# Query and key parts stored once, in order of use, and an opening in another order, in a 4-layer transformer on 8 cores

## The chip, the cores and the metric

The kernel runs on the 8 cores of one Trainium2 chip. Each core takes one half of one of the 4 batch elements: it computes the outputs of 256 of the 512 tokens, and what the other 256 tokens contribute to attention it computes as well, for itself. No core waits for another. The time is that of the slowest core, in device microseconds (us).

## The reference

Input x is 4 x 512 x 288, with one condition vector of 288 per batch element. Four blocks follow one another:

- **L0**: modulated attention with 16 heads of width 18, then a mixture of 4 experts (top 2, MLP 288 to 1152 to 288).
- **L1**: a rotation. U is the Q factor of a 288 x 64 matrix P, R is the matrix exponential of a skew matrix made from the condition, and x becomes x + (x U R - x U) U^T.
- **L2**: modulated attention in which each head's query and key are normalised (mean taken off, divided by the deviation), then a gelu MLP.
- **L3**: modulated attention and a gelu MLP.

```
mod = silu(c) @ w_mod + b_mod          # shift, scale, gate, twice
h   = ln(x) * (1 + scale) + shift
q, k, v = heads(h @ w_qkv + b_qkv)
x   = x + gate * (softmax(q k^T / sqrt(18)) v @ w_proj + b_proj)
x   = x + gate2 * mlp(ln(x) * (1 + scale2) + shift2)
```

In the code the attention layers are numbered l = 0, 1, 2 (L0, L2 and L3 of the reference).

## The kernel before, in words

Every product that must be exact to float32 is made of two rounded halves: `h_high` and `h_low` for the tokens, `wqkv_h` and `wqkv_l` for weights, and each projection runs high x high, low x high and high x low (L438 to L442). Attention scores do the same in one product: the contraction has 18 x 3 = 54 rows (`KM`), filled as q = (high, low, high) and k = (high, high, low), so that one matmul gives all three terms. Two further rows (54 and 55) carry the negated row maximum against rows of ones in `kT`.

To bring the heads into this form the program goes through DRAM, here called **the bounce**. TensorE projects queries and keys in five chunks of up to 128 columns (`project_qk`; in layer 1 the heads are first normalised token by token and turned by `heads_transposed`). ScalarE writes the high part of a chunk (`high_part`, L1181), VectorE the low part (`low_part`, L1369). The high parts are stored from ScalarE's DMA queue (`store_high`, L1188), the low ones from SyncE's (`store_low`, L913), into `q_parts` and `k_parts`, which have three slots a row: the part that appears twice is stored twice. SyncE then loads the heads, 4 at a time, with 54 rows of one transfer (`load_heads`, L924). The order of the chunks is (1, 3, 0, 2, 4): keys 0 to 127, keys 128 to 255, queries 0 to 127, then the rest. Keys 0 to 7 and queries 0 to 3 have to be there before the first product of scores (`max_scores`, L503), whose row maxima VectorE takes (`maximum`, L1388). Behind the first 15 of these **maximum tiles** come the **beats**: 64 in layers 0 and 1, 32 in layer 2, each with a block of scores (`scores`, L534), its exponential on ScalarE, and a maximum tile ahead of use; every fourth beat four `values` products (L554).

Layer 0 also carries the QR factorisation of P as side work: 64 **column steps** (`column_products`, L611, three matmuls in six passes on TensorE; `step`, L1562 to L1575, five operations on VectorE). Each step needs the one before it, so TensorE and VectorE hand it back and forth. A table (`side_work`) says where each step stands: 4 in the opening ("pre"), 4 between the chunks ("start"), 6 in the bounce, 7 between maximum tiles, 43 spread over the beats.

Each engine executes its program in the order written; so does SyncE, which issues loads and waits. Before attention of layer 0 it issues, in this order: condition, x, the modulation matrices of half-layer 0, their bias, the three pieces of w_qkv (into `stage`), small things; then the first three MLP pieces (3 x 0.4 to 0.6 MB, when `stage` is free), the modulation matrices of half-layer 1 (`load_mods(1)`, 1.3 MB), the rows of ones in `kT` (L934, two transfers of 160 KB in runs of 512 bytes, from a tile of 16 partitions into 10), and then the bounce.

Of the kernel before, what the change touches and what calls it, by code (L numbers as in the profile page):

```python
# [26 lines left out]
P = 128  # L27
# [6 lines left out]
G = 4  # L34
# [14 lines left out]
SLOTS = {"k": ((0, 2), (2, 3)), "q": ((0, 3, 2), (1, 2))}  # L49
# [9 lines left out]
CHUNKS = (1, 3, 0, 2, 4)  # L59
# [22 lines left out]
def side_work():  # L82
# [6 lines left out]
    places = [("pre", 0)] * 4 + [("start", i) for i in range(4)] + [("bounce", 0)] * 6 + [("max", 2 * i + 1) for i in range(7)]  # L89
# [40 lines left out]
def tiles_until(l, beat):  # L130

    per = NQ[l] // P * G
    ahead, lead = per - 1, per + per // 2
    if beat < 0:
        return ahead
    return min(per * NG, ahead + 1 + beat + min(3 * (beat + 1) // 4, lead - ahead))

# [65 lines left out]
def build(nc, dram, known=None):  # L203
    ctx = ExitStack()
    with ctx:
# [124 lines left out]
        parts_of = {w: nc.dram_tensor(f"{w}_parts", [C, 3, N], F32, kind="Internal").ap() for w in "qk"}  # L330
# [58 lines left out]
        def part_stores(l, i, kind, part):  # L389

            what = [("qk"[i % 2], 0, P, (i // 2) * P)] if i < 4 else [("q", 0, RS, 2 * P), ("k", RS, 2 * RS, 2 * P)]
            for w, r0, r1, f in what:
                n = NQ[l] if w == "q" else N
                dst = parts_of[w][f:f + r1 - r0, slice(*SLOTS[w][kind]), 0:n]
                yield dst, part[r0:r1, 0:n].bitcast(F32).unsqueeze(1).to_broadcast([r1 - r0, dst.shape[1], n])
# [5 lines left out]
        def _(pe):  # L401
# [58 lines left out]
            def project_qk(l, i):  # L460

                n = NQ[l] if i in (0, 2) else N
                bank = open_bank(pe, (l, "QK", i), (4, 5, 6, 3, 4)[CHUNKS.index(i)])
                by_chunk = {"ready": qkv_ready(l)} if i == CHUNKS[0] else {}
                three(bank[:, 0:n], qkv_columns(i * P, P), tokens(0, n), **by_chunk).then_inc(*bank_filled((l, "QK", i)))
# [11 lines left out]
            def heads_transposed(l, t):  # L477
# [5 lines left out]
                for i in CHUNKS:  # L483
                    o = head_banks[i][:, t * P:(t + 1) * P]
                    if i < 4:
                        done = nc.tensor.transpose(o, qk[:, t, C * (i % 2) + P * (i // 2):C * (i % 2) + P * (i // 2) + P], eye)
                    else:
                        for j in range(2):
                            done = mmul(o[RS * j:RS * (j + 1), :], qk[:, t, C * j + 2 * P:C * (j + 1)], eye, start=True, stop=True)
# [1485 lines left out]
```

## Time and profile before

| | |
|---|---|
| times of three runs | 759.34, 765.34, 771.71 us (median 765.34) |
| profiled execution | 760.22 us, span 758.4 us on the slowest core |
| spans of the eight cores | 742.4 to 758.4 us, mean granted clock 0.83 to 0.855 |
| TensorE busy | 612.6 us (81%) |
| VectorE / ScalarE / GpSimd busy | 414.6 / 264.4 / 194.2 us |
| DMA | 57.30 MB, 10.03 MB written to DRAM |

By stages of the slowest core: the opening until the first projection 0 to 30 us, the chunks of layer 0 to 44, its bounce to 66, its maximum tiles to 85, its beats to 223, the experts and the rotation to about 460, the bounce of layer 1 from 487 to 509, its attention to 595, layer 2's bounce from 655 to 670, the end at 758. A busy share says little here: the same TensorE is 90% busy in the beats and idle in the bounces.

### The profile page before, as it was taken

The page shows a single profiled execution, that of the slowest core. Times are in us where ns is not written, and L with a number is a line of the kernel's source. Part 1 is how long each engine was busy: PE and PEld are TensorE (multiplying, and loading weights), DVE is VectorE, ACT ScalarE, POOL GpSimd, SP SyncE. Part 2 cuts the span into 40 slices and gives each one's busy share as a digit, 9 for nine tenths or more (in the row PEclk, how much of TensorE's full clock was granted, in tenths as well). Part 3 has the DMA queues.
Part 4 walks back from the last instruction along what each step waited for, and adds up shares of the span by engine and source line. Part 5 has one row for each costly group of instructions (what it writes and reads, how often), then busy time and mean ns, then how long its engine had stood idle before and what let it go on. Part 6 is the DMA issues. An engine that isn't in the chain of part 4 may idle for free.

```text
span 758.4 us, 9446 instructions; the slowest of 8 cores (742.4 to 758.4 us)
## 1 busy us (share of the span) xinstructions
PE 612.6 (81%) x3223; PEld 426.4 (56%) x3223; DVE 414.6 (55%) x1264; ACT 264.4 (35%) x429; POOL 194.2 (26%) x178
## 2 busy tenths in 40 slices
PE   3656888988996988999989988517999898648877
PEld 3445544545664767677677766305454468444447
DVE  4754868573315455666766854726873334536431
ACT  1400225333222440541703513201577180404743
POOL 4100016220002370360542714000142142201513
PEclk9975879688568798989969996557999989876988
DMA  7855111101302010140340310267112230441100
GB/s 178 231 199 159 42 32 41 43 22 49 102 0 80 0 52 20 32 140 24 103 127 1 105 46 18 88 172 188 32 43 64 62 113 25 149 149 32 41 2 16
DMA packets 30666, 57.30 MB, mean 76 GB/s; under 512 B 3126, under 2 KB 16314, under 8 KB 30618
## 3 DMA queue, kind: packets, MB, share of 16 engines
q1 hardware_dynamic: 26748, 50.04, 23.2%
q10 hardware_dynamic: 3870, 6.65, 2.8%
q8 instruction: 26, 0.43, 0.2%
q14 instruction: 22, 0.18, 0.1%
HBM read 45.50 MB, written 10.03 MB: 73 GB/s over the span
## 4 chain that ended last, share of the span: by engine, by line
PE 53%; DVE 25%; DMA 9%; ACT 5%; issue 5%; POOL 1%; SPq 1%; DVEq 0%; ACTq 0%
PE ps L554 6%; PE ps L534 5%; PE ps L438 4%; DVE mx L1388 4%; PE ps L611 4%; PE ps L503 4%; DMA qT<-q_parts 4%; PE ps L439 3%; PE ps L440 3%; PE ps L772 3%; DMA q_parts<-pT 3%; DVE v_c L1572 3%; PE ps L774 2%; PE ps L773 2%; DMA qT<-xhat 2%
## 5 line engine op out<-in xcount | busy, mean ns | idle before, releaser
L1388 DVE TENSOR_REDUCE mx<-ps 128x1 f32<-128x512 f32 x160 | 103.5, 685 | 63.6 <-PE ps L503 58.1
L1228 ACT ACTIVATE pT<-ps 128x512 f32<-128x512 f32 x160 | 90.1, 597 | 128.0 <-PE ps L534 121.4
L1048 POOL TENSOR_TENSOR w_l<-stage,w_h 128x1152 fp32r<-128x1152 f32 (+1 forms) x21 | 50.4, 2407 | 239.7 <-ACT w_h L1170 239.7
L503 PE MATMUL ps<-kT,qT 128*128 128x512 f32 x160 | 73.5, 495 | 40.7 <-DMA qT<-q_parts 37.2
L1054 POOL TENSOR_TENSOR hid_l<-hid,hid_h 128x512 fp32r<-128x512 f32 (+1 forms) x54 | 66.3, 1230 | 139.2 <-ACT hid_h L1267 138.7
L534 PE MATMUL ps<-qT,kT 128*128 128x512 f32 (+1 forms) x192 | 78.6, 452 | 9.6 <-DMA qT<-xhat 8.7
L611 PE MATMUL ps<-v_c 96*96 96x64 f32 (+54 forms) x384 | 55.7, 287 | 32.3 <-DVEq L1575 26.7
L611 PEld LDWEIGHTS ps<-v_c 96*96 96x96 f32 x384 | 51.1, 210 | 52.3 <-DVEq L1575 45.3
L1265 ACT ACTIVATE hid<-ps,b 128x512 f32<-128x512 f32 (+1 forms) x54 | 35.1, 650 | 92.2 <-PE ps L442 88.9
L772 PE MATMUL ps<-w_h,hid_h 128*128 128x288 f32 x198 | 66.6, 336 | 0.1
L503 PEld LDWEIGHTS ps<-kT,qT 128*128 128x128 f32 x160 | 36.1, 232 | 51.8 <-issue 38.5
L554 PE MATMUL ps<-pT,vals 128*32 128x512 f32 (+1 forms) x384 | 61.8, 611 | 1.9 <-ACT pT L1228 1.5
L774 PE MATMUL ps<-w_h,hid_l 128*128 128x288 f32 x198 | 61.7, 311 | 0.0
L773 PE MATMUL ps<-w_l,hid_h 128*128 128x288 f32 x198 | 61.6, 311 | 0.0
L534 PEld LDWEIGHTS ps<-qT,kT 128*128 128x128 f32 x192 | 39.1, 218 | 31.5 <-issue 24.4
L438 PE MATMUL ps<-h_high,w_h 128*128 128x512 f32 (+1 forms) x108 | 48.6, 450 | 4.6 <-ACT h_high L1162 4.3
L440 PE MATMUL ps<-h_high,w_l 128*128 128x512 f32 (+1 forms) x108 | 44.1, 409 | 0.0
L439 PE MATMUL ps<-h_low,w_h 128*128 128x512 f32 (+1 forms) x108 | 44.1, 409 | 0.0
L772 PEld LDWEIGHTS ps<-w_h,hid_h 128*128 128x128 f32 x198 | 39.9, 202 | 5.0 <-issue 3.2
L773 PEld LDWEIGHTS ps<-w_l,hid_h 128*128 128x128 f32 x198 | 40.3, 204 | 0.1
L774 PEld LDWEIGHTS ps<-w_h,hid_l 128*128 128x128 f32 x198 | 40.3, 203 | 0.0
L1200 ACT ACTIVATE xhat<-ps 8x512 f32<-8x512 f32 (+3 forms) x15 | 7.7, 512 | 90.4 <-PE ps L519 90.4
(225 smaller groups left out, 1074.2 us busy)
## 6 DMA issues: line engine op xcount, KB each, us to landing
stage<-in_L_w SPq DMA_DIRECT2D x24, 576.0 KB, 4.0
mod_columns<-in_mod_columns SPq DMA_DIRECT2D x6, 864.0 KB, 7.7
kT<-k_parts SPq DMA_DIRECT2D x12, 432.0 KB
qT<-q_parts SPq DMA_DIRECT2D x8, 432.0 KB
k_parts<-pT ACTq DMA_DIRECT2D x6, 512.0 KB, 5.4
stage<-in_L_w_qkv SPq DMA_DIRECT2D x6, 432.0 KB, 3.4
stage<-in_L_w SPq DMA_DIRECT2D x6, 432.0 KB, 4.8
stage<-in_w_skew SPq DMA_DIRECT2D x6, 384.0 KB, 3.8
```

The source lines that it names most:

```text
L438: mmul(out, w[0][c], h[0][c], start=(c == 0), stop=False)
L439: mmul(out, w[0][c], h[1][c], start=False, stop=False)
L440: mmul(out, w[1][c], h[0][c], start=False, stop=False)
L503: mmul(bank, qT[:, g, j, t * P:(t + 1) * P], kT[:, g // 2, j, :], start=True, stop=True).then_inc(*bank_filled((l, "M", k)))
L534: done = mmul(bank[:, i * n:(i + 1) * n], kT[:, g // 2, h, kb * P:(kb + 1) * P], qT[:, g, h, 0:n], start=True, stop=True)
L554: done = mmul(av_bank[0][HP * j:HP * (j + 1), 0:n], vals[:, kb, HP * h:HP * (h + 1)], pT[:, step % 2, u * n:(u + 1) * n], start=(kb == 0), ...
L611: done = mmul(bank[0:CH, j:D], v_c[:, c, j:j + 1].to_broadcast([CH, CH]), v_c[:, c, j:D], start=(c == 0), stop=(c == NC3 - 1))
L772: mmul(bank[:, 0:C], hi, w2_h[:, m, :], start=(m == 0), stop=False)
L773: mmul(bank[:, 0:C], hi, w2_l[:, m, :], start=False, stop=False)
L774: done = mmul(bank[:, 0:C], lo, w2_h[:, m, :], start=False, stop=(m == MH - 1))
L1228: run(pT[:, step % 2, j * N:(j + 1) * N], bank, ACT.Exp, scale=SCALE).then_inc(*read(l, "S", beat))
L1388: v.tensor_reduce(mx[g % 2][:, t * G + j:t * G + j + 1], bank, AX_X, ALU.max).then_inc(*read(l, "M", k))
```

## The change

- `q_parts` and `k_parts` become one tensor `parts` with **two** slots a row, high and low, each stored once. The rows are in order of use: groups of 4 heads in the order q0, k0, k1, q1, k2, k3, q2, q3 (`GROUPS`). The five chunks have 126 rows (7 heads; the last 72), so that the first two hold q0, k0 and k1. A chunk that holds queries and keys is stored by two DMAs of 36 to 90 rows. Queries are projected and stored for all 512 tokens in layer 2 too, where it was 256.
- Each group of heads is loaded by two DMAs, one of 36 rows and one of 18 rows (the high part again).
- In layer 0 the rows of ones are filled in the opening, behind `load_mods(0)` and ahead of the modulation bias and the w_qkv pieces. Layer 0's bounce stands ahead of the first three MLP pieces and `load_mods(1)`.
- The column steps stand as: 2 in the opening, 4, 3 in the bounce, 7, and 48 in the beats.
- In the opening VectorE takes the moments of x after two column steps, and the reciprocal of the silu row after these. `center_heads(b_qk)` moves from expert 0 to the bounce of layer 0.

SyncE's queue, before. (`stage<-in_L_w` are MLP pieces; `low_part_stored_1` and the like are the stores of a chunk that have landed.)

```order
L905 DMA gates<-in_gate_bias 128x288
L963 DMA mod_bias<-in_mod_bias 128x36
L884 DMA stage<-in_L_w_qkv 128x864 x2
...
L892 DMA stage<-in_L_w 128x1152 [waits qkv_low_by_vector] x2
L892 DMA stage<-in_L_w 96x1152 [waits qkv_low_by_vector]
L903 DMA mod_columns<-in_mod_columns 128x1728 [waits mod_ready]
...
L934 DMA kT<-ones 10x32x128 x2
L913 DMA k_parts<-pT 128x512 [waits low_part] x2
L913 DMA q_parts<-pT 128x512 [waits low_part]
L924 DMA kT<-k_parts 54x4x512 [waits low_part_stored_1,high_part_stored_1]
L924 DMA kT<-k_parts 54x4x512 [waits high_part_stored_3,low_part_stored_3,low_part_stored_1,high_part_stored_1]
L924 DMA qT<-q_parts 54x4x512 [waits queries_cleared,low_part_stored_0,high_part_stored_0]
```

SyncE's queue now.

```order
L920 DMA gates<-in_gate_bias 128x288
L948 DMA kT<-ones 10x32x128 [waits value_ones_set]
L948 DMA kT<-ones 10x32x128
L986 DMA mod_bias<-in_mod_bias 128x36
L899 DMA stage<-in_L_w_qkv 128x864 x2
...
L928 DMA parts<-pT 72x512 [waits low_part]
L928 DMA parts<-pT 54x512
L928 DMA parts<-pT 90x512 [waits low_part]
L928 DMA parts<-pT 36x512
L943 DMA qT<-parts 36x4x512 [waits queries_cleared,low_part_stored_0,high_part_stored_0]
L943 DMA qT<-parts 18x4x512
L943 DMA kT<-parts 36x4x512 [waits high_part_stored_1,low_part_stored_1,low_part_stored_0,high_part_stored_0]
```

The fill of ones has moved from ahead of the bounce to ahead of the w_qkv pieces, and the MLP pieces and the second modulation matrices, which stood ahead of the bounce, now stand behind all its loads.

TensorE in the beats of layer 0, before (L534 is a beat's scores, L503 a maximum tile, L611 a column step, named by the width of its columns).

```order
L534 MATMUL ps<-qT,kT 128x512
L503 MATMUL ps<-kT,qT 128x512
L611 MATMUL ps<-v_c 96x32 x3
L534 MATMUL ps<-qT,kT 128x512
L503 MATMUL ps<-kT,qT 128x512
L534 MATMUL ps<-qT,kT 128x512
L503 MATMUL ps<-kT,qT 128x512
L611 MATMUL ps<-v_c 96x31 x3
```

And now, around the steps of the same widths.

```order
L568 MATMUL ps<-pT,vals 32x512 x4
L625 MATMUL ps<-v_c 96x34 x3
L548 MATMUL ps<-qT,kT 128x512
L517 MATMUL ps<-kT,qT 128x512
L625 MATMUL ps<-v_c 96x33 x3
L548 MATMUL ps<-qT,kT 128x512
L517 MATMUL ps<-kT,qT 128x512
L625 MATMUL ps<-v_c 96x32 x3
L548 MATMUL ps<-qT,kT 128x512
L517 MATMUL ps<-kT,qT 128x512
L625 MATMUL ps<-v_c 96x31 x3
```

A beat without a step stood between steps; now four steps follow one another, one to a beat. The diff, without the mere renamings:

```diff
-SLOTS = {"k": ((0, 2), (2, 3)), "q": ((0, 3, 2), (1, 2))}
+GROUPS = (("q", 0), ("k", 0), ("k", 1), ("q", 1), ("k", 2), ("k", 3), ("q", 2), ("q", 3))
+CHUNK_HEADS = 7
+CHUNKS = 5
-CHUNKS = (1, 3, 0, 2, 4)
...
-    places = [("pre", 0)] * 4 + [("start", i) for i in range(4)] + [("bounce", 0)] * 6 + [("max", 2 * i + 1) for i in range(7)]
+    places = [("pre", 0), ("pre", 1)] + [("start", i) for i in range(4)] + [("bounce", 0)] * 3 + [("max", 2 * i + 1) for i in range(7)]
     left = D - len(places)
...
-        parts_of = {w: nc.dram_tensor(f"{w}_parts", [C, 3, N], F32, kind="Internal").ap() for w in "qk"}
+        parts = nc.dram_tensor("parts", [2 * C, 2, N], F32, kind="Internal").ap()
...
+        def stored(i, kind, part):
+
+            rows, runs = chunk_rows(i), {}
+            for row in range(rows.start, rows.stop):
+                w = GROUPS[row // (G * HD)][0]
+                runs.setdefault(w, []).append(row)
+            for w, run in runs.items():
+                a, b = run[0], run[-1] + 1
+                yield parts[a:b, kind if w == "k" else 1 - kind, :], part[a - rows.start:b - rows.start, :].bitcast(F32)
...
             def project_qk(l, i):
-                n = NQ[l] if i in (0, 2) else N
-                bank = open_bank(pe, (l, "QK", i), (4, 5, 6, 3, 4)[CHUNKS.index(i)])
...
+                bank = open_bank(pe, (l, "QK", i), (4, 5, 6, 3, 4)[i])
...
             def load_heads(l, w, g):
-                for i in {"q": ((0,), (0, 2), (2,), (2, 4)), "k": ((1,), (1, 3), (3,), (3, 4))}[w][g]:
+                first = G * GROUPS.index((w, g))
+                for i in range(first // CHUNK_HEADS, (first + G - 1) // CHUNK_HEADS + 1):
...
-                src = parts_of[w].rearrange("(h d) s n -> h (d s) n", d=HD)[G * g:G * (g + 1), :, 0:n].rearrange("h r n -> r h n")
-                sp.dma_start(dst[r:r + KM, :, 0:n].bitcast(F32), src).then_inc(*dma(f"heads_loaded_{w}{g}", l))
+                heads = parts[HD * first:HD * (first + G), :, 0:n]
+                both = heads.rearrange("(h d) s n -> h (d s) n", d=HD).rearrange("h r n -> r h n")
+                high = heads[:, w == "q", :].rearrange("(h d) n -> d h n", d=HD)
+                for src, a, b in ((both, 0, 2), (high, 2, 3)):
+                    sp.dma_start(dst[r + a * HD:r + b * HD, :, 0:n].bitcast(F32), src).then_inc(*dma(f"heads_loaded_{w}{g}", l))
...
             load_mods(0)
+            sp.wait_ge(*on("value_ones_set"))
+            fill_ones(0)
             sp.dma_start(mod_bias[:, :, :], dram["mod_bias"]).then_inc(*dma("mod_bias_loaded"))
...
+            attention(0)
             for i in range(3):
                 load_piece(("mlp", 0, 0, i))
             load_mods(1)
-            attention(0)
...
                 side("bounce", l)
+                if l == 0:
+                    dve.wait_ge(*on("normed_bias_loaded"))
+                    center_heads(b_qk[:, :], P)
...
+            side("pre", 0)
+            dve.wait_ge(*on("silu_exp", "row"))
             lin_step(v.tensor_scalar(mod_products[:, :], mod_products[:, :], 1.0, None, ALU.add))
-            lin_step(v.reciprocal(mod_products[:, :], mod_products[:, :]))
-            lin_step(v.tensor_tensor(silu_row[:, :], silu_row[:, :], mod_products[:, :], ALU.mult))
-            side("pre", 0)
+            side("pre", 1)
             for t in range(TB):
                 dve.wait_ge(*on(f"x_loaded_{t}"))
                 row_moments(0, "T1", t)
+            lin_step(v.reciprocal(mod_products[:, :], mod_products[:, :]))
+            lin_step(v.tensor_tensor(silu_row[:, :], silu_row[:, :], mod_products[:, :], ALU.mult))
```

## Rows read from the trace of the kernel before

**Rows 1.** Page, the chain that ended last, by engine.

```profile
PE 53%; DVE 25%; DMA 9%; ACT 5%; issue 5%; POOL 1%; SPq 1%; DVEq 0%; ACTq 0%
```

**Rows 2.** Timeline of SyncE's queue, layer 0; columns: start us, us, engine, line, operation.

```profile
30.95 11.91 SPq L934 DMA_DIRECT2D kT<-ones  x2
42.90 7.63 SPq L913 DMA_DIRECT2D k_parts<-pT  x2
50.58 0.45 SPq L913 DMA_DIRECT2D q_parts<-pT  x1
55.51 0.27 SPq L924 DMA_DIRECT2D qT<-q_parts  x1
```

**Rows 3.** Windows in layer 0's bounce; last columns: granted clock, DMA share, GB/s.

```profile
48.00:50.00 2.00, 0.77 (x6) 0.60 (x5) 1.01 (x5) 0.00 (x0) 0.00 (x0) 0.50 0.14 44
58.00:64.00 6.00, 0.06 (x1) 0.00 (x0) 0.99 (x5) 0.00 (x0) 0.00 (x0) 0.50 0.60 162
```

**Rows 4.** Timeline, the opening; in brackets the idle time before and what ended it.

```profile
18.12 0.92 ACT L1170 ACTIVATE wqkv_h<-stage 128x864 fp32r<-128x864 f32 x1 [13.06 <-DMA stage<-in_L_w_qkv]
...
21.77 0.92 ACT L1170 ACTIVATE wqkv_h<-stage 96x864 fp32r<-96x864 f32 x1 [0.65 <-DMA stage<-in_L_w_qkv]
...
26.00 0.78 ACT L1161 ACTIVATE h_full<-ps,modT 128x512 f32<-128x512 f32 x1 [3.31 <-DVEq L1449]
...
29.79 0.77 PE L438 MATMUL ps<-h_high,wqkv_h 128*128 128x512 f32 x1 [4.26 <-DVE h_low L1351]
```

**Rows 5.** Window in layer 2 in which only the fill of ones moves.

```profile
644.00:652.00 8.00, 4.17 (x22) 2.37 (x22) 3.90 (x8) 4.10 (x6) 0.83 (x2) 0.71 0.14 39
```

**Rows 6.** Timeline, layer 0's bounce, TensorE and VectorE.

```profile
49.58 1.21 PE L611 MATMUL ps<-v_c 96*96 96x54 f32 x6 [1.23 <-DVEq L1575]
...
65.35 1.20 PE L503 MATMUL ps<-kT,qT 128*128 128x512 f32 x2 [7.29 <-DMA qT<-q_parts]
...
66.16 1.29 DVE L1388 TENSOR_REDUCE mx<-ps 128x1 f32<-128x512 f32 x2 [6.99 <-PE ps L503]
```

**Rows 7.** Timeline and a window, layer 1's bounce.

```profile
487.17 0.38 ACTq L1188 DMA_DIRECT2D k_parts<-pT  x1
...
498.91 0.27 SPq L924 DMA_DIRECT2D qT<-q_parts  x1
...
509.00 2.94 PE L503 MATMUL ps<-kT,qT 128*128 128x512 f32 x5 [19.48 <-DMA qT<-q_parts]
...
488.00:498.00 10.00, 1.53 (x4) 0.55 (x2) 6.32 (x19) 3.15 (x5) 0.00 (x0) 0.50 1.02 314
```

**Rows 8.** Timeline, layer 2's bounce.

```profile
655.20 0.37 ACTq L1188 DMA_DIRECT2D k_parts<-pT  x1
...
663.40 0.27 SPq L924 DMA_DIRECT2D qT<-q_parts  x1
...
670.31 1.62 PE L503 MATMUL ps<-kT,qT 128*128 128x512 f32 x3 [10.41 <-DMA qT<-q_parts]
```

**Rows 9.** TensorE in the beats of layer 0: timeline, and its waits, 65 to 230 us.

```profile
120.73 0.48 PE L534 MATMUL ps<-qT,kT 128*128 128x512 f32 x1
...
122.56 0.47 PE L534 MATMUL ps<-qT,kT 128*128 128x512 f32 x1
...
123.11 0.40 PE L534 MATMUL ps<-qT,kT 128*128 128x512 f32 x1
...
PE ps L611 <- DVEq L1575: 10.8, 16, 1.3
```

**Rows 10.** Timeline, VectorE in expert 0: the piece of work that moves.

```profile
277.65 0.75 DVE L1685 TENSOR_REDUCE head_sum<-b_qk 128x32 f32<-128x576 f32 x1
```

**Rows 11.** Sending the row maxima: issue and first scores in layer 0; the chain in layer 1.

```profile
78.15 1.11 ACTq L1203 DMA_DIRECT2D qT<-xhat  x1
...
84.69 0.63 PE L534 MATMUL ps<-qT,kT 128*128 128x512 f32 x1
...
518.33 6.97 DMA qT<-xhat
```

More of the change, by code:

```diff
@@ L136, in tiles_until, with chunk_heads, chunk_rows, chunk_width @@
     return min(per * NG, ahead + 1 + beat + min(3 * (beat + 1) // 4, lead - ahead))
+def chunk_heads(i):
+    return slice(CHUNK_HEADS * i, min(CHUNK_HEADS * (i + 1), 2 * NH))
+def chunk_rows(i):
+    heads = chunk_heads(i)
+    return slice(HD * heads.start, HD * heads.stop)
+def chunk_width(i):
+    return chunk_rows(i).stop - chunk_rows(i).start
 def block_at(g, step, u):
@@ L482, in heads_transposed @@
                 pe.wait_ge(*on("heads_normalised", t))
[L483 to L489, printed above, removed]
+                for i in range(CHUNKS):
+                    done = nc.tensor.transpose(head_banks[i][0:chunk_width(i), t * P:(t + 1) * P], qk[:, t, chunk_rows(i)], eye)
                     if t == TB - 1:
@@ L685, in attention @@
                 if l != 1:
-                    for k, i in enumerate(CHUNKS):
+                    for i in range(CHUNKS):
                         project_qk(l, i)
-                        if l == 0 and k:
-                            side("start", k - 1)
+                        if l == 0 and i:
+                            side("start", i - 1)
                 side("bounce", l)
@@ L825, in rot_back @@
                 mmul(bank[:, 0:C], zT[:, t % 2, :], w_rot[:, :], start=True, stop=True).then_inc(*bank_filled(("rX", t)))
-            side("pre", 0)
+            for i in range(2):
+                side("pre", i)
             pe.wait_ge(*on("first_constants_loaded"))
@@ L931, in attention @@
                     filled(sp, "rX", TB - 1)
[L932 to L935 removed]
+                if l:
+                    fill_ones(l)
+                for i in range(2):
                     store_low(l, i)
[L937 to L940 removed]
+                for w, g in GROUPS[0:3]:
+                    load_heads(l, w, g)
+                for i in range(2, CHUNKS):
                     store_low(l, i)
[L942 to L943 removed]
+                for w, g in GROUPS[3:]:
                     load_heads(l, w, g)
@@ L1230, in attention @@
             def attention(l):
-                for i in CHUNKS:
+                for i in range(CHUNKS):
                     high_part(l, i)
-                store_high(l, CHUNKS[-1])
+                store_high(l, CHUNKS - 1)
                 if l:
@@ L1719, in attention @@
                 per = nb // NG
-                if l != 1:
-                    for k, i in enumerate(CHUNKS):
-                        low_part(l, i)
-                        if l == 0 and k:
-                            side("start", k - 1)
-                else:
-                    for i in CHUNKS:
-                        low_part(l, i)
+                for i in range(CHUNKS):
+                    low_part(l, i)
+                    if l == 0 and i:
+                        side("start", i - 1)
                 side("bounce", l)
+                if l == 0:
+                    dve.wait_ge(*on("normed_bias_loaded"))
+                    center_heads(b_qk[:, :], P)
                 for k in range(tiles_until(l, -1)):
@@ L1815, in _ @@
                     turn_weights()
-                    dve.wait_ge(*on("normed_bias_loaded"))
-                    center_heads(b_qk[:, :], P)
                 for t in range(TB):
```

76 lines of the change are left out of this document (29 added, 47 removed).

## The prediction

> **What bounds the kernel now.** I read the chain of waits first: TensorE holds 53% of it, VectorE 25%, DMA 9% [rows 1]. Then the timelines of the stages that the change touches. The opening ends when TensorE starts its first projection at 29.79 us; before that ScalarE rounds the three w_qkv pieces as they land (18.12 to 22.7) and then waits for VectorE, which delivers the modulation only at 26.00 [rows 4]. In layer 0's bounce TensorE finishes its column steps and then idles 7.29 us until the first scores at 65.35; VectorE's first maximum is at 66.16 [rows 6]. SyncE's queue says why: it stands in the two fills of ones from 30.95 to 42.9, and in the two low stores behind them until 50.5, so that the third low store leaves only at 50.58 and the load of q0 at 55.51 [rows 2]. Meanwhile the DMA engines are nearly idle, at a share of 0.14 [rows 3], the share that the fill has when it moves alone in layer 2 [rows 5]. In layers 1 and 2 the bounce is a DMA matter: stores at a share of about 1.0, then head loads, and TensorE waits 19.48 and 10.41 us [rows 7, 8]. The beats of layer 0 are the opposite: TensorE is full and the only wait of size is the column step's, 10.8 us in 16 waits on VectorE [rows 9]. So the change frees time in the bounces and spends some in the opening and the beats.
>
> **The opening.** The fill moves in front of the modulation bias and the weights. Its 320 KB take 8 us alone, at 39 to 41 GB/s and a share of 0.14, about two of sixteen engines [rows 5]. On those engines everything behind it comes up to 8 us later. The last piece of w_qkv, here at 21.77 [rows 4], would come at 29.8; since the fourteen others are through by then, I take 28.5. ScalarE then rounds it (0.92) and writes `h_full` and `h_high` (26.00 to about 27.45 today, 1.45), and VectorE, which has now done its weight halves earlier, adds one low half (0.7): first product at 31.6, **1.8 us later** than today. The bounds are 25.0 (no delay: the last piece is rounded at 22.7 as today, plus 1.45 and 0.7, since VectorE loses two column steps and is early) and 35 (every piece waits the full 8 us and SyncE's issue stalls besides).
>
> **Layer 0's bounce.** From the first projection to the third bounce step of TensorE it is 49.58 - 29.79 = 19.8 us today, and that step is over on VectorE some 2.4 us later, at 22.2. The change keeps just these three, adds `center_heads` (two operations of 0.75 [rows 10] and their hand-over, 1.9), and then takes the first maximum: at 24.1 after the first projection. The heads are no later: the first store can leave some 5.5 us after the first projection (seven products of at most 0.77 us [rows 4]), no fill and no 3 MB of loads stand before it, and layer 2 takes 15.1 us from there to the first scores with more bytes stored [rows 8]: 20.6 at most. So the steps set it, and the first maximum comes at 31.6 + 24.1 = 55.7 instead of 66.16: **-10.4 us**, the opening's loss included.
>
> What is late next is the sending of the first row maxima. Today they leave at 78.15 into idle DMA queues and the first scores follow at 84.69, 6.5 us later, held by other work [rows 11]. Now the MLP pieces and `load_mods(1)` fall there, as `load_mods(4)` does in layer 1, where the same transfer takes 6.97 us of the chain [rows 11]. **+1 us** (0 to 3).
>
> **Five more column steps in the beats** (48 for 43). In the opening and the bounce they lay beside waits; here they lie in TensorE's own time. A beat without a step takes 123.11 - 122.56 = 0.55 us, the beat before it, with a step behind another step, 120.73 to 122.56, 1.83 us [rows 9]. Putting a step into a plain beat costs the difference, 1.3 us, and the step behind it, which had a beat's distance to its predecessor, now waits for VectorE too, up to 1.3 us more [rows 9]; four values products in some beats hide part of that. I take 1.7 us each, **+8.5 us**, between 0.7 (the matmuls alone) and 2.5: 3.5 to 12.5.
>
> **Layer 1's bounce.** Today it is 11.7 us from the first store to the issue of the last of the first three head loads, and 10.1 us to the first scores [rows 7]. In the first stretch 3.15 MB are stored: 576 rows of 2 KB twice for the high parts, and 384 for the low. Now it is 576 once and 252, 1.70 MB. At today's rate that would be 6.3 us; but today's stores have 128 rows, and the transfers of 54 rows run at a share of only 0.60 and 162 GB/s [rows 3]. At that rate 1.70 MB take 10.4 us. The new stores have 36 to 90 rows, so I take the middle, 8.4. The loads carry the same bytes, in 36 and 18 rows: 8 to 10.1, I take 8.6, as the q0 load no longer stands last. Sum 17 for 21.8: **-5 us** (-8.5 to 0).
>
> Here a rule of the Trainium skill speaks against the edit. The row first: 54 rows, share 0.60, and the fill 0.14 [rows 3, 5]. "DMA: Bandwidth & Descriptors", section "Why a DMA increments its semaphore by 16 and not by 1", says that a copy is cut over the largest number of engines up to 16 that divides the outermost size on both sides, and always over the lowest-numbered ones. By that rule (54 gives 9 of 16, the fill 2) the trace agrees. By that rule 72, 54, 90 and 36 rows would use 12, 9, 15 and 12 engines, and an estimate for the busiest engine is 69 rows of stores and 60 of loads for 96 and 72 today; layer 1 would gain 5 us, not the 8.5 of the bytes.
>
> **Layer 2's bounce** takes 8.2 + 6.9 us [rows 8]. Its queries were half width and are now whole, so the stores shrink less (2.42 to 1.70 MB) and at the slow rate not at all; the loads do not grow. One chunk fewer is awaited, 0.8 us. **-1.7 us** (-5 to +2). The 1.6 us of extra projection lie in TensorE's 10.41 us of waiting. `center_heads` leaves expert 0, where VectorE is not what TensorE waits for: 0. Three more store issues of 0.4 us on ScalarE's queue lie beside the transfers: 0, and at most 1 us a bounce if they come before a high part.
>
> **Sum** against the profiled execution of 760.22 us: -10.4 + 1 + 8.5 - 5 - 1.7 = -7.6, so about **753 us**. The median of the runs shown is 765.34, with 759.34 the lowest; I predict on the side of the profiled execution.
>
> **Rivals.**
> 1. *The fill costs nothing and the steps little* (0.22). If the fill finds the ring free, the first product comes at 25.0, the first maximum at 49.1 (-17), the steps cost their matmuls only (+3.5): -17 + 1 + 3.5 - 5 - 1.7 = -19, 741 us. For it: VectorE was the last wait of the opening [rows 4]. Against: the weights stand behind the fill in one queue, and it held SyncE for 11.9 us here [rows 2].
> 2. *Stores on few engines are no cheaper* (0.15). Half the bytes at half the engines: layers 1 and 2 give 0, layer 0 keeps its term since steps bound it: -10.4 + 1 + 8.5 = -0.9, 759 us. The few-row rate of rows 3 is for it, the full 1.0 share of today's stores [rows 7] neither way. By the skill's rule above the truth lies between this one and my sum.
> 3. *The fill blocks the opening* (0.15), the rival on the other side. The fill and the store caught behind it held SyncE 19.5 us [rows 2]. If the weight pieces are issued that late, the last lands some 16 us later than now, the first product comes at 46, and the sum is 753 + 14.4 = 767, slower by 7. It decides from a first product at 39.2 on, where the gains of the sum are used up. Against: the queues are shorter in the opening than behind 3 MB of loads, and the fill itself is 8 us of work [rows 5].
> The change does what it says, as the two orders of SyncE's queue show; no chance is set aside for that.
>
> **The numbers.** My forecast has 0.48. The range of 8 in 10 is 741 to 766: the unknown terms of the sum give about 745 to 761, and the ends take in most of rivals 1 and 3 and the spread of the runs. A measurement of this kernel tells 2% (15 us) from no change. Faster by over 2% (below 745): rival 1 and the lower edge of mine, 0.24. Slower by over 2% (above 775): a worse rival 3, 0.06. Within: 0.70.
>
> **What would show it.** The last w_qkv rounding on ScalarE at 27 to 29 us (18 to 23 would be rival 1, beyond 35 rival 3). The first maximum of layer 0 at 55 to 57, with a column step and not a DMA before it. The stretch from there to the end of the beats (157 us today, to 223) longer by 8 to 10. Layer 1 from first store to first scores in 17 us, layer 2 in 13 to 14; share in the stores under 1.0. The prediction falls with the price of the steps or with the place of the fill; those two terms are the least certain.

## The result, and the profile after

The changed kernel takes 773.07 us in the median of four runs (767.9 to 775.32), the kernel before beside it 762.34; the ratio is **1.0157, 95% interval [1.0116, 1.0198]**. The whole interval lies above 1: the kernel is slower, by less than 2%, where a gain of 7 us was forecast, and its median lies outside the range of 741 to 766. Times are medians of all runs of a version; the ratios leave out the slow ones, in which a die ran at a lower clock than the other or the time was over 1.5% above the fastest. The profiled execution took 771.19 us, with a span of 769.4 on its slowest core, number 7.

By stages: each mark is the median over the eight cores of a profiled execution, and each number is the distance of a mark from the one before it. Both kernels were profiled twice:

| until | before | again | after | again | forecast change |
|---|---|---|---|---|---|
| first high part, layer 0 | 33.1 | 33.2 | 33.9 | 32.9 | +1.8 |
| first maximum | 33.9 | 33.6 | 21.5 | 21.9 | -12.2 |
| first exponential | 19.2 | 19.2 | 21.3 | 20.7 | +1 |
| last exponential (the beats) | 130.3 | 132.3 | 148.2 | 147.9 | +8.5 |
| first gelu | 24.8 | 24.9 | 23.6 | 23.7 | 0 |
| first high part of layer 1 (experts, rotation) | 239.8 | 238.9 | 245.7 | 248.5 | 0 |
| first maximum, then first exponential | 22.3, 16.9 | 22.2, 17.0 | 19.9, 18.3 | 20.0, 17.7 | -5 |
| first high part of layer 2 | 125.8 | 126.6 | 126.1 | 125.4 | 0 |
| first maximum, then first exponential | 18.6, 11.1 | 18.9, 12.5 | 19.6, 12.2 | 18.9, 12.8 | -1.7 |

The bounce of layer 0 gave what was forecast; the beats took 16 to 18 us more where 8.5 were allowed, the experts' stage 6 to 10 where nothing was, and layers 1 and 2 gave back next to nothing. At the first exponential of layer 2 the changed kernel is 13 us behind in the mean of the two profiles, where the sum of the forecast had it 7.6 ahead. Of that difference of 21 us the beats are 8, the experts' stage 8, and layers 1 and 2 together 7; the other stages take 2 off. The two profiles of each kernel agree to 3 us in every stage, so these lengths came back in a second execution.

The opening after, from SyncE's queue (columns as in [rows 2]) and the timeline of ScalarE and TensorE; it answers to [rows 4].

```profile
6.24 10.71 SPq L948 DMA_DIRECT2D kT<-ones  x2
16.99 4.06 SPq L986 DMA_DIRECT2D mod_bias<-in_mod_bias  x1
21.09 1.37 SPq L899 DMA_DIRECT2D stage<-in_L_w_qkv  x3
...
25.98 0.92 ACT L1193 ACTIVATE wqkv_h<-stage 128x864 fp32r<-128x864 f32 x1 [19.00 <-DMA stage<-in_L_w_qkv]
...
29.25 0.92 ACT L1193 ACTIVATE wqkv_h<-stage 96x864 fp32r<-96x864 f32 x1 [0.68 <-DMA stage<-in_L_w_qkv]
...
32.38 0.76 PE L457 MATMUL ps<-h_high,wqkv_h 128*126 128x512 f32 x1 [9.20 <-DVE h_low L1373]
```

The fill held SyncE for 10.7 us and the bias behind it for 4.1, so the first piece of w_qkv is issued at 21.09. The last rounding starts at 29.25 (forecast 28.5), the first projection at 32.38 (31.6).

Layer 0's bounce after, timeline of SyncE, TensorE and VectorE; it answers to [rows 2, 6].

```profile
42.55 0.80 SPq L943 DMA_DIRECT2D qT<-parts  x2
44.67 2.30 SPq L943 DMA_DIRECT2D kT<-parts  x4
...
52.42 1.21 PE L625 MATMUL ps<-v_c 96*96 96x56 f32 x6 [1.24 <-DVEq L1596]
...
55.59 1.19 PE L517 MATMUL ps<-kT,qT 128*128 128x512 f32 x2 [1.97 <-DMA kT<-parts]
...
56.47 0.69 DVE L1409 TENSOR_REDUCE mx<-ps 128x1 f32<-128x512 f32 x1
```

The head loads leave at 42.55 to 47 instead of 50 to 55.8, and TensorE's wait ahead of the first scores is 1.97 us where it was 7.29. That wait ends on a head load. VectorE, though, is busy with its column step and the centring until 56.45, and takes the first maximum right behind them; the chain of waits runs through them:

```profile
54.11 0.65 DVE v_c L1593 x3
...
54.89 0.77 DVE head_sum L1706
...
55.68 0.77 DVE b_qk L1707
...
56.47 1.29 DVE mx L1409 x2
```

So the last column step and the centring set the first maximum. It is the same on all eight cores in both profiles of the changed kernel: VectorE sits idle for under 0.1 us between the centring and the first maximum, where it sat idle for 5.1 to 9.0 us on the cores of the kernel before.

The bounces of layers 1 and 2 after, chain of waits (start, us, what) and windows (columns as in [rows 3]); they answer to [rows 7, 8].

```profile
506.05 5.04 DMA parts<-pT
...
513.22 7.76 DMA kT<-parts
...
521.23 2.95 PE ps L517 x5
...
677.00 7.16 DMA kT<-parts
...
684.40 1.62 PE ps L517 x3
```

```profile
505.00:512.00 7.00, 0.76 (x2) 0.00 (x0) 3.43 (x7) 3.42 (x5) 0.00 (x0) 0.50 0.73 202
513.50:520.50 7.00, 0.00 (x0) 0.00 (x0) 1.26 (x6) 0.00 (x0) 0.00 (x0) 0.50 0.73 230
668.50:676.00 7.50, 6.34 (x28) 4.41 (x26) 3.82 (x7) 3.46 (x5) 0.90 (x2) 1.00 0.70 209
```

The stores now run at a DMA share of 0.70 to 0.73 and 202 to 209 GB/s, where those of [rows 7] ran at 1.02 and 314. Fewer bytes go at two thirds of the rate.

The beats of layer 0 on core 4, windows view, first of before and then of after.

```profile
85.40:212.90 127.50, 113.47 (x632) 67.39 (x631) 77.15 (x292) 45.80 (x76) 24.35 (x12) 0.81 0.14 43
```

```profile
76.80:225.60 148.80, 131.46 (x662) 79.48 (x661) 82.11 (x316) 46.13 (x77) 24.36 (x12) 0.72 0.15 42
```

Thirty TensorE instructions more (632 to 662: five steps of six passes) and 24 of VectorE, and TensorE is busy 18 us longer. Six passes of a step take 1.21 us at a granted clock of 0.50 [rows 6] and 0.69 at 1.00 (the step at 122.03 us of the kernel before), so thirty explain 3 to 6. The rest is in the next-to-last group: the granted clock was 0.81 and is 0.72. The waits have hardly grown, as TensorE's waits in the beats after show, in total us, times and longest. (Before, over the beats alone, it was 9.8 in 13; the 10.8 in 16 of [rows 9] count the maximum tiles too.)

```profile
PE ps L625 <- DVEq L1596: 10.3, 18, 1.3
```

### The profile page after: what moved, and what is told of

The parts are those of the page before. It is cut to its first block, busy times and chain, and to the rows that moved or that the text cites. A ratio compares the mean times of both kernels' runs of the same rounds, so it can differ in the third digit from the quotient of the medians.

```text
span 769.4 us, 9461 instructions; the slowest of 8 cores (757.9 to 769.4 us)
## 1 busy us (share of the span) xinstructions
PE 625.0 (81%) x3211; PEld 434.1 (56%) x3211; DVE 416.6 (54%) x1264; ACT 264.8 (34%) x429; POOL 193.4 (25%) x178
## 4 chain that ended last, share of the span: by engine, by line
PE 55%; DVE 22%; DMA 8%; issue 5%; ACT 5%; SPq 3%; POOL 1%; DVEq 0%; ACTq 0%
PE ps L568 7%; PE ps L548 5%; PE ps L625 5%; PE ps L457 4%; PE ps L517 4%; PE ps L458 4%; PE ps L459 3%; PE ps L786 3%; DMA qT<-xhat 3%; DVE mx L1409 3%; DVE v_c L1593 3%; PE ps L788 2%; PE ps L787 2%; DMA kT<-parts 2%; PE ps L632 2%
## 5 line engine op out<-in xcount | busy, mean ns | idle before, releaser
L1250 ACT ACTIVATE pT<-ps 128x512 f32<-128x512 f32 x160 | 90.4, 597 | 144.6 <-PE ps L548 138.7
L548 PE MATMUL ps<-qT,kT 128*128 128x512 f32 (+1 forms) x192 | 81.0, 465 | 12.8 <-DMA qT<-xhat 12.0
L625 PEld LDWEIGHTS ps<-v_c 96*96 96x96 f32 x384 | 52.7, 216 | 51.3 <-DVEq L1596 34.2
L625 PE MATMUL ps<-v_c 96*96 96x64 f32 (+54 forms) x384 | 56.8, 288 | 25.8 <-DVEq L1596 18.3
L568 PE MATMUL ps<-pT,vals 128*32 128x512 f32 (+1 forms) x384 | 64.3, 639 | 1.9 <-ACT pT L1250 1.5
L1193 ACT ACTIVATE w_h<-stage 128x1152 fp32r<-128x1152 f32 (+2 forms) x36 | 36.6, 1034 | 0.7 <-ACT xhat L1222 0.7
```

The lines of the kernel that those rows point to most:

```text
L548: done = mmul(bank[:, i * n:(i + 1) * n], kT[:, g // 2, h, kb * P:(kb + 1) * P], qT[:, g, h, 0:n], start=True, stop=True)
L568: done = mmul(av_bank[0][HP * j:HP * (j + 1), 0:n], vals[:, kb, HP * h:HP * (h + 1)], pT[:, step % 2, u * n:(u + 1) * n], start=(kb == 0), ...
L625: done = mmul(bank[0:CH, j:D], v_c[:, c, j:j + 1].to_broadcast([CH, CH]), v_c[:, c, j:D], start=(c == 0), stop=(c == NC3 - 1))
L1250: run(pT[:, step % 2, j * N:(j + 1) * N], bank, ACT.Exp, scale=SCALE).then_inc(*read(l, "S", beat))
```

## The experiments

**What I asked.** Theory S: the table of steps (48 in the beats) makes the loss. Rivals: the fill in the opening, or the centring of `b_qk` in the bounce. In the tables of steps below, the numbers are those of the opening, between the chunks, in the bounce, between maximum tiles and in the beats.

*`a_old_steps`: the change with the old table, 4/4/6/7/43.*

```diff
-    places = [("pre", 0), ("pre", 1)] + ... + [("bounce", 0)] * 3 + ...
+    places = [("pre", 0)] * 2 + [("pre", 1)] * 2 + ... + [("bounce", 0)] * 6 + ...
```

> The changed kernel with the column steps where they were: 4 in the opening, 4, 6 in the bounce, 7, 43 in the beats. Theory 'steps': the stretch of layer 0's beats (first to last exponential, median of the cores) goes from 148 us back to about 130, the bounce gets three steps of 2.4 us longer (first maximum at about 63 instead of 55.5), so the whole is some 10 us faster than the changed kernel, ratio to the kernel before about 1.003. Rival 'place in time': the beats are slow because of what runs around them since they begin earlier, whatever the number of steps; then they stay at about 148 and the whole is 5 to 7 us slower than the changed kernel, ratio about 1.025.

754.37 us, ratio 0.9902 [0.9855, 0.9948]; beats 131.0, first maximum 7 us later (62.6). Taking back the table alone turns the change into a gain. It is a larger one than the 1.003 expected: the beats gave back 17.2 us and the bounce took 7.1, as the theory had it, but the experts' stage was 7.2 us shorter too (238.5), which it had not.

*`b_new_steps`: the kernel before with the new table, 2/4/3/7/48, and nothing else.*

```diff
-    places = [("pre", 0)] * 4 + ... + [("bounce", 0)] * 6 + ...
+    places = [("pre", 0)] * 2 + ... + [("bounce", 0)] * 3 + ...
```

> The kernel before with nothing changed but the table of column steps: 2 in the opening, 4, 3 in the bounce, 7, 48 in the beats. Theory 'steps': the beats take about 148 us for 130, the bounce still waits for its DMAs (no gain), the opening gains 2 to 4 us: ratio about 1.02. Rival 'place in time': beats at 130 to 135, ratio 0.995 to 1.00.

776.05 us, 1.0193 [1.0126, 1.0259]; beats 150.7, clock 0.70. The loss appears whole without any other part of the change, and the rival (beats of 130 to 135 us) falls.

*`a_fill_late`: the change with layer 0's fill behind the small loads, at the head of the bounce.*

```diff
             load_mods(0)
-            sp.wait_ge(*on("value_ones_set"))
-            fill_ones(0)
...
+                if l == 0:
+                    sp.wait_ge(*on("value_ones_set"))
+                fill_ones(l)
```

> The changed kernel with the fill of ones behind all small loads of the opening, just ahead of the bounce's stores. If the fill ahead of the weights is what holds the opening, the first piece of w_qkv is rounded at 18 to 20 us instead of 26, the first projection comes at 25 to 27 instead of 32.4, and the whole is 5 to 6 us faster than the changed kernel (ratio about 1.008). Rival: the fill then holds SyncE and the two DMA engines when the first low stores are due, the first maximum of layer 0 stays at 54 to 56 and nothing is gained (ratio about 1.016).

766.45 us, 1.0078 [1.0046, 1.011]. Its opening, SyncE and TensorE:

```profile
6.70 2.10 SPq L899 DMA_DIRECT2D stage<-in_L_w_qkv  x3
...
26.10 0.77 PE L457 MATMUL ps<-h_high,wqkv_h 128*126 128x512 f32 x1 [4.13 <-DVE h_low L1372]
```

The first projection comes 6.3 us earlier and the bounce is as short as in the change (22.1 for 21.5): the early fill cost 6 us and hid nothing that needed hiding.

*`a_center_back`: the change with `center_heads(b_qk)` back in expert 0.*

```diff
-                if l == 0:
-                    dve.wait_ge(*on("normed_bias_loaded"))
-                    center_heads(b_qk[:, :], P)
```

> The changed kernel with center_heads(b_qk) back in expert 0. Theory 'stall': the experts of layer 0 take 6 us more in the changed kernel because the short piece of VectorE work that left expert 0 changed where TensorE stalls and its granted clock falls; with it back, the stretch from the first gelu to the first high part of layer 1 goes from 245.7 to about 240 us, ratio about 1.008. Rival: the clock there follows from something else (when the stage begins, which steps came before), and the stretch stays at 244 to 250, ratio about 1.016.

766.27 us, 1.0052 [1.0012, 1.0092]; first part to first maximum 20.3 for 21.5. So 1.2 us of the centring's 1.9 come back. The total gained more than that, in the experts' stage: 240.9 for 245.7, which is what theory "stall" had named, though the other runs don't bear it out (below).

*`a_storage_only`: the kernel before with the new storage, chunks and loads alone.*

```diff
-        parts_of = {w: nc.dram_tensor(f"{w}_parts", [C, 3, N], ...) for w in "qk"}
+        parts = nc.dram_tensor("parts", [2 * C, 2, N], ...)
```

> The kernel before with the storage of the changed one alone (one tensor, two slots, chunks and loads in order of use); column steps, order of the opening, fill, MLP pieces ahead of the bounce and center_heads as before. It has 3.5 MB less... of that, 1.2 MB a layer in layers 0 and 1. Theory 'few rows, few engines': layer 1 from the first high part to the first maximum takes 19.5 to 20 us as in the changed kernel (22.3 before), layer 2 does not gain (18.6 to 19.6), layer 0's bounce is held by the fill as before; ratio 0.99 to 1.00. Rival 'the loads and pieces around it hid the gain': layer 1 gains 5 us or more here, ratio 0.985 or less.

755.88 us, 0.9931 [0.9899, 0.9963]. Layer 0's first maximum comes 2.6 us earlier (64.4). Layer 1's comes 19.9 us after the first high part for 22.3, then 17.9 to the first exponential for 16.9: the storage gives a little, in layers 0 and 1.

*`a_old_fill_late`: the change with the old table and the fill late.*

> The changed kernel with the column steps where they were before and the fill of ones behind the small loads of the opening. If the two effects add up (the steps' place cost 2.5%, the fill's place 0.8%), the ratio to the kernel before is 0.982 to 0.985. If the two column steps more in the opening take what the late fill gives (VectorE is then the last to be ready), it is 0.986 to 0.990.

751.72 us, 0.9887 [0.9829, 0.9944]; beats 135.4. The effects do not add up in full: the late fill brings the first high part 2.1 us forward here (31.9 for the 34.0 of `a_old_steps`), where it brought 6.5 with two column steps fewer in the opening (27.4 for 33.9).

**Why five steps cost 18 to 20 us.** Next, parts of a step by themselves, in the kernel before.

*`b_doubled`: the matmuls of steps 26, 33, 40, 46 and 53 computed twice; VectorE does nothing more.*

```diff
+                if j in DOUBLED:
+                    for c in range(NC3):
+                        done = mmul(bank[0:CH, j:D], ...)
```

> The kernel before with five column steps of the beats' products computed twice (three matmuls more, no VectorE work; steps that follow a beat without one). It tells TensorE's own work from the chain: theory 'chain': five steps cost 20 us because of their waits and the clock that follows them, and five matmul groups alone cost 2 to 4 us, ratio 1.003 to 1.006. Rival 'work': any work added to TensorE in the beats costs several times its length, by the clock; then the beats are 10 us or more longer, ratio 1.012 or more.

762.1 us, 1.0023 [0.999, 1.0056]; beats 136.4, clock 0.77. The products alone cost 4 to 6 us of beats (130.3 and 132.3 before) and leave the clock.

*`b_filler`: a matmul of 128x256 for nobody ahead of the wait of the 24 steps that follow one another.*

```diff
+                if j in FILLED:
+                    mmul(bank[:, 0:N // 2], kT[:, 0, 0, 0:P], kT[:, 0, 1, 0:N // 2], start=True, stop=True)
```

> The kernel before with a matmul for nobody of 128 x 256 ahead of the wait in the 24 column steps that follow a step in the previous beat. Theory 'waits lower the clock': TensorE's short waits on VectorE are what precedes the low stretches; with something to do in them the granted clock of the beats rises from 0.78 towards 0.85 or more and the beats get shorter by 4 to 10 us in spite of 24 matmuls more, ratio 0.988 to 0.995. Rival: the waits have nothing to do with it; 24 matmuls more cost about 5 us, ratio 1.005 to 1.01, clock 0.78 or lower.

765.26 us, 1.0063 [1.0023, 1.0104]; beats 137.5, clock 0.78. Work in the waits bought no clock.

*`b_clumped`: 43 steps as before, but in runs of four.*

```diff
-    places += [("beat", 0, 62 * i // left) for i in range(left)]
+    clumped = sorted([b for b in range(62) if b % 6 < 4] + [5])
+    places += [("beat", 0, b) for b in clumped]
```

> The kernel before with its 43 column steps of the beats in runs of four (four beats with a step, two without) where it has runs of two and three with one beat between. It tells the number of steps from their density. Rival 'number': the beats cost by the number of steps, so they stay at 129 to 134 us and the ratio is 0.995 to 1.005. Theory 'density': long runs, in which each step waits for the one before it, bring the low clock; the beats take 140 us or more, ratio 1.012 or more.

765.35 us, 1.0057 [1.001, 1.0104]; beats 133.7, clock 0.76. How close steps stand is a small matter.

The dose: *`a_best8`, `a_best11` and `a_dose46`*, the change with the fill late and 2/4/8/7/43, 2/4/11/7/40 and 2/4/5/7/46.

> The changed kernel with the late fill and the steps 2 in the opening, 4, 8 in the bounce, 7, 43 in the beats. The opening is then 4 us shorter than with 4 steps in it and the bounce 4.9 us longer: ratio 0.985 to 0.990, as with the old table.

> As a_best8 with 11 column steps in the bounce and 40 in the beats. Three steps more in the bounce cost 7.3 us there. If a step in the beats costs 3.6 to 4 us throughout, the beats shrink by 11 to 12 us and the ratio is 0.980 to 0.984. If the price is only paid above 43 steps, the beats shrink by 3 us or less and the ratio is 0.990 to 0.995.

> The changed kernel with the late fill and 46 column steps in the beats (2 in the opening, 4, 5 in the bounce, 7). If each step above 43 costs 4 us in the beats (20 us for five), these take 142 to 144 us, and the ratio is 0.995 to 1.00. If the low clock sets in at some density, they are either at 132 to 136 or already at 146 to 149 us.

759.6 us, 1.0018 [0.998, 1.0055]; 759.74, 1.0011 [0.9969, 1.0053]; 758.55, 1.0003 [0.9964, 1.0041]. Beats 142.1, 127.8 and 141.2 us. The 43 steps of the first took 142 us at a clock of 0.70, where the same number took 130 to 135 elsewhere, which no theory had foreseen. The ratios of the first two miss what was expected of them (0.985 to 0.990, and 0.980 to 0.995), and no step of the argument explains that.

**More steps, or steps moved?** Theory N says that the number in the beats counts, theory M that the move out of opening and bounce does.

*`b_again5`: five whole steps for nobody put into beats 9, 19, 29, 39 and 48 of the kernel before, products and VectorE's five operations, nothing moved.*

```diff
+    for i, b in enumerate(AGAIN):
+        put(("beat", 0, b), "again", i)
```

> The kernel before, its table unchanged (43 steps in the beats), with five whole steps for nobody put into five beats that hold none: three matmuls on TensorE and the five operations on VectorE, written where nobody reads. Theory N (the number of steps in the beats sets the loss, by their work on both engines and the clock that is granted there): the beats grow from 130 us to 145 to 150, ratio 1.015 to 1.02, as with the new table alone. Theory M (it is the move out of the opening and the bounce, or where the other steps then stand): the beats grow by the work and the waits alone, 5 x 1.3 to 1.9 = 7 to 9 us, ratio 1.006 to 1.012 since nothing is saved in the bounce.

766.97 us, 1.0102 [1.0072, 1.0133]; beats **147.6**, clock 0.70. In the beats N is right (145 to 150) and M, which had 137 to 139, is wrong. The ratio, however, lies in M's range and not in N's: the experts' stage was 7 us shorter than before (232.8, at a clock of 0.90), which neither theory has.

*`b_tail5` and `a_tail5`: before, and the change with the fill late, with 2/4/3/7/43 and the last five steps behind the beats.*

```diff
-    left = D - len(places)
+    left = D - len(places) - 5
...
+    places += [("tail", 0)] * 5
```

> The kernel before with the new table's opening and bounce (2, 4, 3, 7) but 43 steps in the beats and the last five behind them, in the last products of attention 0. Theory N: the beats are 128 to 134 us as before; the five steps cost up to 12 us behind them, less what the projection hides, and the bounce is 3 us shorter: ratio 1.00 to 1.012. Theory M: the beats are 142 to 150 us all the same, ratio 1.02 or more.

> The change with the fill behind the small loads and 43 steps in the beats, the last five behind them. Theory N: beats 128 to 134 us where the same kernel with 48 had 145.7, plus 5 to 12 us behind them; ratio 0.99 to 1.00 where it had 1.0078. Theory M: beats 142 to 146 us, ratio 1.008 to 1.02.

777.3 us, 1.0249 [1.0129, 1.0368], and 750.96, 0.9889 [0.9804, 0.9974]. Beats 137.0 and 136.1 where 48 steps took 150.7 and 145.7, clock 0.77 in both. That is above the 128 to 134 that N had and far below the 142 or more of M: the steps taken out gave back most of the loss, not all. Behind the beats the five steps cost 10 us (34.3 and 34.2 to the first gelu for 24.8 and 23.6), so moving them there gains little by itself. The ratio of `b_tail5` lies in M's range, that of `a_tail5` beyond N's better end; the experts' stage makes that difference, 247.6 us in the one and 232.2 in the other.

*`a_old_late_center`: old table, fill late, centring in expert 0.*

> The change with the table of before, the fill behind the small loads and the centring of b_qk back in expert 0: the best version so far (0.9887) with the third edit taken back. If the centring costs its 1.9 us in the bounce: ratio 0.986 to 0.989. If it lies beside the head loads there: 0.9887 again.

**745.5 us, 0.9823 [0.9681, 0.9966]**, the lowest median of all versions, and faster than both kernels; the interval is too wide to tell it from `a_old_fill_late`. The bounce is 26.6 us for the 28.5 there: the 1.9 us of the centring. The rest of the difference lies in the beats (130.1 for 135.4, clock 0.78 for 0.77) and in the experts' stage (233.1 for 237.3, clock 0.90 for 0.86).

*`before_2` and `after_2`: each kernel profiled once more.*

> The kernel before once more, for a second profile of its stages. If the lengths of the stages belong to the kernel: beats 128 to 132 us, experts and rotation 238 to 242 us. If the experts' length belongs to the execution: beats 128 to 132, experts anywhere in 230 to 250.

> The changed kernel once more, for a second profile. If the beats' loss belongs to the kernel: beats 145 to 150 us with a granted clock of 0.70 to 0.72. If the 5.9 us that the experts' stage was longer belong to it too: 244 to 250 us there; if they belong to the execution, anywhere in 230 to 250.

758.86 and 773.71 us. Their stages stand in the first table: the beats' 148 us at a clock of 0.72 came back, and so did the experts' length.

**Work and clock apart.** In every core's beats I counted, in windows of 1 us, how many had a granted clock under 0.75 (its lower level, 1.2 GHz). Within one kernel the cores differ in that count, and the stage grows by 0.35 us for each us of it (fitted within each of the 20 profiled executions of 8 cores, of 18 kernels; execution by execution the slope is 0.25 to 0.57). With that slope each kernel can be set to the same 65 us of low clock:

| | steps in the beats | low clock, us | beats, mean of cores | at 65 us of low clock |
|---|---|---|---|---|
| before, before_2 | 43 | 57, 63 | 130.1, 132.5 | 132.8, 133.3 |
| a_old_steps, a_storage_only, b_clumped | 43 | 63, 64, 64 | 133.0, 133.7, 133.8 | 133.8, 134.1, 134.1 |
| a_best8 | 43 | 83 | 140.8 | 134.5 |
| a_best11 | 40 | 57 | 127.9 | 130.6 |
| a_dose46 | 46 | 70 | 141.2 | 139.5 |
| b_again5 | 43 + 5 | 83 | 145.1 | 138.7 |
| after, after_2 | 48 | 86, 83 | 148.4, 147.3 | 141.3, 141.1 |
| b_new_steps, a_fill_late, a_center_back | 48 | 91, 84, 89 | 150.3, 147.3, 149.9 | 141.4, 140.8, 141.5 |
| b_tail5, a_tail5 | 43 | 64, 60 | 136.3, 135.8 | 136.7, 137.5 |
| a_old_fill_late, a_old_late_center | 43 | 64, 61 | 134.7, 132.3 | 135.1, 133.6 |
| b_doubled, b_filler | 43, and products for nobody | 61, 62 | 135.3, 136.8 | 136.8, 138.0 |

At equal clock the changed kernel's five more steps cost 141.2 - 133.1 = **8 us**; the other 9 or so go with 24 more us at the lower clock (84 for 60). Both are estimates by the fitted slope. The parts are less sharp than these two numbers: other versions with 43 steps stand at 133.6 to 135.1, those with a tail at 137, and the five steps for nobody of `b_again5` cost 5.6. The same can be seen in two single rows beside those of core 4 above: `a_old_steps`, core 1 (43 steps at a clock like that of after), and `b_again5`, core 2 (48 at one like that of before).

```profile
82.20:221.70 139.50, 125.59 (x632) 76.21 (x631) 77.06 (x291) 46.02 (x76) 24.34 (x12) 0.73 0.13 39
```

```profile
86.10:219.30 133.20, 116.70 (x662) 70.40 (x661) 82.03 (x316) 46.28 (x77) 24.34 (x12) 0.82 0.13 41
```

43 steps take 127.5 us at 0.81 and 139.5 at 0.73; 48 take 133.2 at 0.82 and 148.8 at 0.72. Along one direction the steps are worth 5.7 to 9.3 us, along the other the clock 12 to 15.6. The kernel before shows the second direction by itself, on the slowest core of its first profile, beside the core 4 above:

```profile
85.40:222.30 136.90, 122.24 (x632) 75.05 (x631) 77.34 (x293) 45.94 (x77) 24.37 (x12) 0.74 0.14 40
```

The same 43 steps take 136.9 us here at 0.74.

## Why the prediction was wrong

- **The step that failed is the price of "Five more column steps in the beats"**: 8.5 us, at most 12.5. The beats grew by 15.6 to 17.9, and by 20.4 where the table alone was changed. By the fit above, the work and waits of the steps cost about 8, as the sum had it. What it left out is that everything else in the beats would take longer too, because more of the stage ran at the lower clock (the other 8 to 9 us): the granted clock was 0.72 for 0.78 and 0.76. The price of a single step was not at fault. The two beats of [rows 9] ran at a clock of 1.00 (the first two lines below; columns as in [rows 3]), and their difference is 1.3 us. Two later beats of the same core, one plain and one with a step behind a step, ran at 0.50 (last two lines), and their difference is 1.2. What was missing is a term for the clock of the whole stage. Its size stood in the profile before: there the beats took 127.5 us on core 4 and 136.9 on core 1, the core that the rows were read from.

```profile
120.73:122.56 1.83, 1.24 (x10) 0.80 (x10) 1.42 (x6) 1.32 (x2) 1.49 (x2) 1.00 0.32 114
122.56:123.11 0.55, 0.55 (x5) 0.47 (x5) 0.51 (x3) 0.36 (x2) 0.55 (x1) 1.00 0.00 0
194.66:195.66 1.00, 1.00 (x5) 0.90 (x5) 0.67 (x5) 0.22 (x2) 0.00 (x0) 0.50 0.48 51
205.78:208.00 2.22, 2.19 (x11) 1.80 (x11) 1.27 (x7) 0.60 (x1) 0.00 (x0) 0.50 0.00 0
```

- **Second: the experts' stage was put at 0**, with the reason that VectorE is not what TensorE waits for there. It was 6 to 10 us longer in both profiles of the changed kernel, at a clock of 0.83 to 0.84 for 0.87, TensorE busy 221 to 224 us for 215 to 216. TensorE runs the same groups of products in both, and the only work that left the stage is the centring. Over the experiments this stage was 230 to 251 us long, and no single edit sorts it: with the fill late 250.7, with 43 steps besides 229.9 and 237.3. With the centring back it was 4 to 5 us shorter in both pairs that differ in nothing else (`a_center_back`, `a_old_late_center`), yet 247.6 in `b_tail5`, which has it there, and 232.2 in `a_tail5`, which has not. The cause stays open.
- **The opening** held within its bounds: the first projection came at 32.38 for 31.6 on the profiled core, 2.6 us later than before for the 1.8 forecast; in the medians the first high part moved by +0.8 and -0.3. Rival 3 (46 us) did not come, though the bias behind the fill was held for 4 us more. What the sum did not ask is whether the fill needed to be there: behind the small loads it costs nothing, 6 us less.
- **Layer 0's bounce** was right: first maximum at 55.5 and 54.8 in the medians and at 56.47 on the profiled core (forecast 55.7). A column step and the centring ended it and not a DMA, as forecast; the head loads were close behind, since without the centring only 1.2 of its 1.9 us came back (`a_center_back`).
- **The first row maxima** cost +1.5 to 2.1 for +1: in the window behind the head loads, where [rows 11] met idle queues, the same transfer took 8.62 us beside the MLP pieces (1.8 of them show as a wait of TensorE).

The chain of waits of after, and a window over that transfer:

```profile
68.27 8.62 DMA qT<-xhat
```

```profile
68.50:76.50 8.00, 5.31 (x27) 3.54 (x25) 7.35 (x24) 0.00 (x0) 0.00 (x0) 0.81 1.04 223
```

- **Layer 1** was sized from the slowest core alone: 17.5 us from the first store to the first scores there, forecast 17. But the slowest core before had the longest bounce of the eight (23.4 us from first high part to first maximum, where the shortest was 20.6), and the medians fell only from 22.3 to 19.9, and the sending of maxima then took 1 us more. So -1.3 for -5.
- **Layer 2** gave +1.2 (mean of the two profiles each, which differ by 1.7 before) for -1.7: 15.8 us from the first high store (issued at 668.56) to the first scores on the slowest core against 15.1 [rows 8]. With queries of full width at two thirds of the rate, the bytes saved bought nothing. Rival 2 was the better guess for layers 1 and 2. By the rule of the Trainium skill that the prediction weighed ("DMA: Bandwidth & Descriptors", "Why a DMA increments its semaphore by 16 and not by 1"), copies of 36 to 90 rows use 9 to 15 engines; the share of 0.70 to 0.73, of stores and loads together 11 to 12 of 16, agrees.

Ahead of the beats the terms came to about 2 us, and for the reasons that the forecast gave. None of the rivals described what came: the one on the other side took the fill for the danger, and the danger was the other of the two terms called least certain, with a bound that ended too soon, and a stage that was put at 0.

**Open.** Why the time at the lower clock rose from about 60 to 85 us. Whole steps brought it (`b_again5`), products alone did not (`b_doubled`), a filler did not, closeness did not; yet `a_best8` had 83 us of it in the mean with 43 steps: 83 to 94 on seven of its eight cores (the other ran the beats in 130 us with 57). In the two kernels profiled twice the clock of the beats came back to 0.02, but which edit will raise or lower it was not found.

## What to carry to other kernels

In a stage where TensorE is 90% busy, price added work by its rows, and then price the whole stage again at the lowest granted clock that any core of the trace shows for it; the range needs both ends. Here the first gives 8.5 us, and the second 7 to 9 more (136.9 us on core 1 before, for the median of 130 and the 127.5 of core 4). Moving work out of a wait into a full stage needs a sum of both: here 12 us of waiting were bought with 16 to 18 of a full engine, and each edit tried alone (storage 0.9931, table 1.0193) told more than their sum. Size terms from the median of the cores as well as from the slowest one, and when a transfer is moved ahead of others, ask first whether anything needs it there.

## What the runs showed that was not expected

- The granted clock of a stage came back in a second execution: 0.72 and 0.72 in the beats of the changed kernel in two executions, 0.78 and 0.76 before, 0.84 and 0.83 in the experts against 0.87 and 0.87.
- It differs between versions by more than an edit's own cost, and far from the edit: the experts' stage ran at 0.84 in `b_tail5` (247.6 us) and at 0.90 in `a_tail5` (232.2), with the same expert products in it.
- Cores of one execution differ as much: in `a_old_steps` the beats took 126.9 us on core 5 and 139.6 on core 1, with 43 and 74 us at the lower clock.
